# Ternary weights clipped from int32, the down weights read behind the first tiles, transposes in batches of eight, masks and bias on VectorE

**Profiler page.** One profiled execution on the slowest core, in us unless ns is written; L12 is line 12 of the kernel. 1 busy time (PEld: TensorE's weight loads), 2 busy tenths in 40 slices (PEclk: granted clock), 3 DMA queues, 4 the chain that ended last, 5 costly groups with the idle time before them and its releaser, 6 DMA issues.

```text
span 3917.9 us, 67339 instructions; the slowest of 8 cores (3886.0 to 3917.9 us)
## 1 busy us (share of the span) xinstructions
PE 3572.7 (91%) x23274; PEld 1852.5 (47%) x23340; DVE 2281.6 (58%) x3965; ACT 1654.7 (42%) x2753; POOL 0.2 (0%) x4
## 2 busy tenths in 40 slices
PE   1004999999999999999999999999999999999998
PEld 0002555555555555555555555555555555555454
DVE  5997655555555655565555655556555655556453
ACT  0001444444444444444444444444444444444343
POOL 0000000000000000000000000000000000000000
PEclk6557999999999999999999999999999999999889
DMA  7772000000000000000000000000000000000000
GB/s 239 248 244 75 17 33 33 32 18 33 33 33 17 33 33 33 30 20 33 33 33 22 29 33 33 33 17 33 33 33 23 28 33 33 33 17 33 33 12 23
DMA packets 39978, 180.72 MB, mean 46 GB/s; under 512 B 5091, under 2 KB 5092, under 8 KB 36836
## 3 DMA queue, kind: packets, MB, share of 16 engines
q1 hardware_dynamic: 39652, 176.41, 13.2%
HBM read 142.85 MB, written 33.55 MB: 45 GB/s over the span
## 4 chain that ended last, share of the span: by engine, by line
PE 91%; DVE 5%; issue 2%; DMA 2%; ACT 0%; SPq 0%; DVEq 0%; ACTq 0%
PE pF L376 23%; PE pF L440 23%; PE pF L368 23%; PE pS L354 6%; PE pF L455 3%; PE pT L333 3%; PE pT L409 2%; PE pS L393 2%; DVE stage L661 1%; DVE stage L664 1%; DVE wsums L643 1%; DMA stage<-wgT 1%; PE pF L423 1%; PE pS L356 1%; PE pT L313 1%
## 5 line engine op out<-in xcount | busy, mean ns | idle before, releaser
L440 PE MATMUL pF<-wd,hqT 128*128 128x512 fp8e4 x4096 | 995.9, 381 | 0.7 <-ACT hqT L532 0.7
L368 PE MATMUL pF<-wg,xqT 128*128 128x512 fp8e4 x4096 | 976.4, 382 | 1.4 <-ACT xqT L526 1.4
L376 PE MATMUL pF<-wu,xqT 128*128 128x512 fp8e4 x4096 | 976.4, 382 | 0.0
L761 DVE SCALAR_TENSOR_TENSOR h_sb<-pF,xst,gsb 128x512 f32<-128x512 f32 x512 | 384.4, 751 | 588.4 <-PE pF L376 588.3
L376 PEld LDWEIGHTS pF<-wu,xqT 128*128 128x128 bf16 x4096 | 392.3, 98 | 429.4 <-issue 23.2
L532 ACT ACTIVATE hqT<-pT,decode 128x512 bf16<-128x512 int16 x512 | 351.6, 687 | 545.8 <-PE pT L333 545.7
L368 PEld LDWEIGHTS pF<-wg,xqT 128*128 128x128 bf16 x4096 | 381.4, 98 | 370.4 <-issue 21.4
L590 ACT ACTIVATE gsb<-pF,xst 128x512 f32<-128x512 f32 x512 | 351.9, 687 | 483.0 <-PE pF L368 482.3
L440 PEld LDWEIGHTS pF<-wd,hqT 128*128 128x128 bf16 x4096 | 369.9, 98 | 337.3 <-issue 15.9
L565 ACT COPY expT<-pT 128x384 bf16<-128x384 bf16 (+1 forms) x512 | 241.9, 472 | 431.5 <-PE pF L423 383.6
L800 DVE TENSOR_REDUCE nmax<-pS 128x1 f32<-128x384 f32 (+1 forms) x512 | 277.6, 542 | 122.1 <-PE pS L401 107.1
(11 more groups left out here) (86 smaller groups left out, 2930.0 us busy)
## 6 DMA issues: line engine op xcount, KB each, us to landing
xb<-x SPq DMA_DIRECT2D x64, 512.0 KB, 5.0
xr<-x SPq DMA_DIRECT2D x64, 512.0 KB, 4.2
y<-xr SPq DMA_DIRECT2D x64, 512.0 KB, 2.8
stage<-wgT SPq DMA_DIRECT2D x11, 2048.0 KB, 23.4
stage<-wuT SPq DMA_DIRECT2D x11, 2048.0 KB, 10.9
stage<-wdT SPq DMA_DIRECT2D x11, 2048.0 KB, 11.3
stage<-wqkvT SPq DMA_DIRECT2D x2, 2048.0 KB, 13.8
stage<-woutT SPq DMA_DIRECT2D x1, 2048.0 KB, 24.0
```

The source lines that it names most:

```text
L368: mm = e.matmul(out=bank(2 * n + 2), lhsT=xqT[t % 2][:, k * 128:(k + 1) * 128], rhs=wg_sb[:, k, n * 512:(n + 1) * 512], start=(k == 0), st ...
L376: mm = e.matmul(out=bank(2 * n + 3), lhsT=xqT[t % 2][:, k * 128:(k + 1) * 128], rhs=wu_sb[:, k, n * 512:(n + 1) * 512], start=(k == 0), st ...
L440: e.matmul(out=bank(nb), lhsT=hqT[:, k * 128:(k + 1) * 128], rhs=wd_sb[:, k, nb * 512:(nb + 1) * 512], start=(k == 0), stop=False)
L761: e.scalar_tensor_tensor(out=h_sb[:, n * 512:(n + 1) * 512], in0=bank(2 * n + 3), scalar=xst[t % 3][:, 26:27], in1=g_sb[n % 2][:], op0=OP. ...
```

**Old kernel.**

| | before |
|---|---|
| time, median of 3 runs | 3892.34 us (3891.34 to 3894.23) |
| the profiled execution's own time | 3919.42 us |
| its span, slowest core | 3917.9 us (cores 3886.0 to 3917.9) |
| TensorE matmul busy | 3572.7 us (91%) |
| VectorE busy | 2281.6 us (58%) |
| ScalarE busy | 1654.7 us (42%) |
| DMA | 180.72 MB, 39978 packets |

**Task.**

```python
def _weight_quant(w):                       # per matrix
    scale = 1.0 / jnp.clip(jnp.mean(jnp.abs(w)), 1e-05)
    return jnp.clip(jnp.round(w * scale), -1.0, 1.0) / scale
def _act_quant(x):                          # per row
    scale = 127.0 / jnp.clip(jnp.max(jnp.abs(x), axis=-1, keepdims=True), 1e-05)
    return jnp.clip(jnp.round(x * scale), -128.0, 127.0) / scale
def _bitlinear(x, w):
    return jnp.einsum('bsi,oi->bso', _act_quant(x), _weight_quant(w))

xn  = _layernorm(x)                                            # (16, 4096, 1024)
ffn = _bitlinear(_silu(_bitlinear(xn, w_gate)) * _bitlinear(xn, w_up), w_down)   # inner 4096
# attention of xn: layer norm with ln_g, ln_b; qkv = . @ w_qkv.T; queries and keys are the same half of it,
# 8 heads of 64, rotary factors on both; keys and values of the windows before, own and after
sim  = jnp.where(mask, NEG, jnp.einsum('bwie,bwje->bwij', bq, bk))     # 128 x 384 per window and head
attn = softmax(sim) @ bv;  attention = attn @ w_out.T
y = x + attention + ffn
```

**Modification.** What it does, part by part. Weights: a piece is scaled into int32 in one pass (ScalarE for most pieces, VectorE for four), and one pass on VectorE clips it to -1 and 1 and writes fp8. ScalarE adds up most absolute values. Gate and up are loaded once and kept in their buffers, some of them inside the space of weights that are not yet written. The down matrix is read by GpSimd's queue while the first tiles run: 16 parts of 1 MB to add up in tile 0 and at the start of tile 1, then 24 rows of 0.5 MB again to scale and clip in tile 1; the first down products take each row as it comes. Transposes of h go eight to a bank, moved 1024 wide. The mask is added on VectorE ahead of the row maximum, the qkv bias on VectorE as it takes the projection from PSUM. The turned queries are moved by ScalarE, not VectorE. Scores of heads 0 and 1 stand at n = 6 and 7, and the down products are cut into twelve shares, not ten. The move of xq stands behind all eight gate moves, its transposes behind the last up products.

The diff, cut to its core:

```diff
+        loads = (("a0", 0, None), ("a1", 1, None), ("a2", 2, None), ("g0", 3, None), ("g1", 4, None),
...
+                 ("g6", 0, (Vwa, 1)), ("g7", 1, (Vwa, 2)), ("u7", 2, (Vwa, 3)),
+                 ("u1", 3, (Vwq, 1)), ("u2", 4, (Vwq, 2)), ("u3", 7, (Vwq, 3)), ("u4", 8, (Vwq, 4)),
+                 ("u5", 0, (Vwq, 5)), ("u6", 1, (Vwq, 6)), ("u0", 6, (Vwq, 7)))
...
+        on_vector = (0, 4, 8, 12)
+        N_GATE, N_ALL = 8, 16
...
+        def gpsimd_engine(e):
+            for p in range(16):
...
+                src = wdT[parts[p] * 256:(parts[p] + 1) * 256, :].rearrange("(b p) n -> p b n", p=128)
+                e.dma_start(out=part_slots[part_slot[p]].rearrange("p (b n) -> p b n", n=D),
+                            in_=src).then_inc(LdP[part_slot[p]], 16)
+            for k in range(8, 32):
+                slot, emptied = row_loads[k]
+                e.wait_ge(*emptied)
+                e.dma_start(out=row_slots[slot], in_=wdT[rows(k), :]).then_inc(LdK[slot], 16)
...
         def tensor_engine(e):
...
+            def transposed(key, pieces):
+                k = nth[key]
+                if k >= 2:
+                    e.wait_ge(St[k % 2], k // 2)
+                for c, piece in enumerate(pieces):
+                    tr = e.transpose(out=pT[k % 2][:, c * 128:(c + 1) * 128], in_=piece, identity=ident[:])
+                tr.then_inc(Tt[k % 2], 1)
...
             def project(t, half):
...
                 for k in range(8):
-                    e.matmul(out=pS[half][:], lhsT=xn2T[:, k * 128:(k + 1) * 128],
-                             rhs=wqkv_sb[:, k, cols], start=(k == 0), stop=False)
-                mm = e.matmul(out=pS[half][:], lhsT=onesrowb[:], rhs=beff[0:1, cols],
-                              start=False, stop=True)
+                    mm = e.matmul(out=pS[half][:], lhsT=xn2T[:, k * 128:(k + 1) * 128],
+                                  rhs=wqkv_sb[:, k, cols], start=(k == 0), stop=(k == 7))
...
             def scores(tp, h):
...
-                    if c == 0:
-                        mm = e.matmul(out=out[:, 0:128], lhsT=ident[:], rhs=tabs["mask0"][:],
-                                      start=False, stop=True)
-                    if c == 2:
-                        mm = e.matmul(out=out[:, 256:384], lhsT=ident[:], rhs=tabs["mask2"][:],
-                                      start=False, stop=True)
...
             def down(t, lo, hi):
...
+                    k, nb = (m // 2, m % 2) if t == 0 else (m % 32, m // 32)
+                    if t == 0 and nb == 0:
+                        e.wait_ge(Vwd, k + 1)
...
+            turn_xn(0)
+            turn_xq(0)
...
+            project(0, 0)
+            project(0, 1)
+            e.wait_ge(Vwq, N_ALL)
-            shares = [0, 7, 14, 21, 28, 34, 40, 46, 52, 58, 64]
+            shares = [0, 5, 10, 15, 20, 25, 30, 36, 42, 48, 54, 59, 64]
             for t in range(NT + 1):
                 tp = t - 1
                 for n in range(8):
-                    if tp >= 0:
-                        turn_h(tp, n)
+                    if t == 1 and n == 2:
+                        e.wait_ge(Ssd, 13)
+                        e.wait_ge(Vsd, 3)
...
+                        total(2, 16)
                     if t < NT:
                         gate(t, n)
+                    if tp >= 0 and n in (0, 1, 3, 4):
+                        turn_h(tp, (0, 1, 1, 2, 3)[n])
+                    if n >= 6 and tp >= 0:
+                        scores(tp, n - 6)
+                    if t < NT:
+                        up(t, n)
                         if n == 0:
                             turn_q(t)
-                        if n == 3 and t + 1 < NT:
+                    if t + 1 < NT:
+                        if n == 2:
                             turn_xn(t + 1)
-                        if n == 6 and t + 1 < NT:
+                        if n == 7:
                             turn_xq(t + 1)
-                    if n == 7 and tp >= 0:
-                        scores(tp, 0)
-                    if t < NT:
-                        up(t, n)
                 if tp >= 0:
-                    for s in range(10):
-                        if s <= 6:
+                    for s in range(12):
+                        down(tp, shares[s], shares[s + 1])
+                        if 1 <= s < 7:
                             scores(tp, s + 1)
-                        down(tp, shares[s], shares[s + 1])
-                        if 1 <= s <= 8:
+                        if 1 <= s < 9:
                             turn_exp(tp, s - 1)
-                        if s >= 2:
-                            values(tp, s - 2)
+                        if 3 <= s < 11:
+                            values(tp, s - 3)
+                    turn_attn(tp, 0)
                 if t + 1 < NT:
                     project(t + 1, 0)
+                    project(t + 1, 1)
                 if tp >= 0:
-                    turn_attn(tp)
-                if t + 1 < NT:
-                    project(t + 1, 1)
+                    turn_attn(tp, 1)
                 if tp >= 0:
                     output(tp)
...
         def scalar_engine(e):
...
+            def scale_piece(j):
...
+                e.activation(out=place[name].bitcast(I32), in_=place[name],
+                             func=AF.Copy, scale=wmean[:, 4 + i:5 + i]).then_inc(Ssc, 1)
...
+            def scale_row(k):
...
+                e.activation(out=row_place[k].bitcast(I32), in_=row_place[k], func=AF.Copy,
+                             scale=wmean[:, 6:7]).then_inc(Ssc, 1)
...
             for t in range(NT + 1):
                 tp = t - 1
                 for n in range(8):
...
                         e.wait_ge(Tg, 8 * t + n + 1)
                         e.activation(out=g_sb[n % 2][:], in_=bank(2 * n + 2), func=AF.Silu,
                                      scale=xst[t % 3][:, 25:26]).then_inc(Ss, 1)
-                        if n == 3 and t + 1 < NT:
-                            move_xn(t + 1)
-                        if n == 6 and t + 1 < NT:
-                            move_xq(t + 1)
+                    if tp >= 0 and n in (0, 1, 3, 4):
+                        move_h(tp, (0, 1, 1, 2, 3)[n])
+                    if n == 0 and t < NT:
+                        move_q(t)
+                    if n == 2 and t + 1 < NT:
+                        move_xn(t + 1)
...
+                if t + 1 < NT:
+                    move_xq(t + 1)
                 if tp >= 0:
-                    soften(tp, 0)
-                    for h in range(1, NH):
+                    for h in range(NH):
                         soften(tp, h)
-                        move_exp(tp, h - 1)
...
+                        if h:
+                            move_exp(tp, h - 1)
...
         def vector_engine(e):
...
+            def clip(stg, out, done, count):
...
+                e.tensor_scalar(out=out, in0=stg.bitcast(I32), scalar1=1.0, scalar2=-1.0,
+                                op0=OP.min, op1=OP.max, saturate=False).then_inc(done, 1)
...
             def row_max(tp, h):
...
+                elif len(cs) == 3:
+                    outer = out[:].rearrange("p (w n) -> p w n", n=128)[:, 0:3:2, :]
+                    chained(e.tensor_tensor(out=outer, in0=outer,
+                                            in1=mask[:].rearrange("p (w n) -> p w n", n=128),
+                                            op=OP.add))
+                settle()
+                e.tensor_reduce(out=nmax[:, h:h + 1], in_=out[:, lo:hi], axis=AX.X, op=OP.max,
                                 negate=True).then_inc(Vmax, 1)
...
+            def take_qk(t):
...
+                e.wait_ge(Tqk, t + 1)
+                e.tensor_tensor(out=by_head(qk2[:])[:, :, 0:64], in0=by_head(pS[0][:]),
+                                in1=by_head(bias[:, 0:512]), op=OP.add).then_inc(Vqk, 1)
```

More of the change, by code:

```diff
@@ L67, in host_consts @@
     jc = np.arange(WS)[None, :]
-    c["mask0"] = np.where(jc >= i, 0.0, NEGM).astype(bf16)
-    c["mask2"] = np.where(jc <= i, 0.0, NEGM).astype(bf16)
+    c["mask"] = np.concatenate([np.where(jc >= i, 0.0, NEGM), np.where(jc <= i, 0.0, NEGM)],
+                               axis=1).astype(bf16)
     c["identb"] = np.eye(128, dtype=bf16)
@@ L116, in build_nc @@
         bsbuf = sb("bsbuf", [128, 8], F32)
-        beff = sb("beff", [1, D], BF16)
+        bias = sb("bias_s", [128, D], BF16)
         tabs = {k: sb("t_" + k, [128, 128], BF16)
-                for k in ("rq0", "rq1", "rq2", "rk", "mask0", "mask2")}
+                for k in ("rq0", "rq1", "rq2", "rk")}
+        mask = sb("mask_s", [128, 256], BF16)
         wmean = sb("wmean", [128, 8], F32)
-        wsums = sb("wsums", [128, 24], F32)
+        wsums = sb("wsums", [128, 48], F32)
         wtot = sb("wtot", [1, 4], F32)
@@ L174, in build_nc @@
         LdC = S("LdC")
-        LdS = [S(f"LdS{i}") for i in range(5)]
+        LdS = [S(f"LdS{i}") for i in range(9)]
+        LdP = [S(f"LdP{i}") for i in range(6)]
```

(248 more changed lines are left out.)

494 lines of the change are left out of this document (249 added, 245 removed).

**Outcome.** The edit saved 3.9% of the run time.

| | before | after |
|---|---|---|
| time, median | 3892.52 us (3891.34 to 3894.23, 4 runs) | 3744.27 us for all 4 runs (3730.45 to 3757.02 for three of them) |
| ratio, 95% interval | | 0.9607 (0.9559 to 0.9655) |
| the profiled execution's own time, its span | 3919.42, 3917.9 us | 3731.52, 3730.0 us |
| matmul busy / VectorE / ScalarE | 91% / 58% / 42% | 93% / 64% / 46% |

The change is faster by 3.9%.

What follows compares the result with a forecast made beforehand. Up to about 345 us TensorE has nothing to do while VectorE is busy 38.83 of 40 us; after that TensorE is the limit. 3892 - 135 (opening) - 20 (steady tiles) = 3737; predicted 3735 us, between 3660 and 3800.

Steps and rivals of the forecast that it cites:

- An opening 165 us shorter: Opening: gate and up read once (40 MB, 125 us), up scaled in 27 us; first gate product at about 180, not 345 us.
- six pieces at four times a 1108 ns move, 27 us: Opening, after the last load: ScalarE scales the up matrix, each piece priced at four 1024-wide moves, 27 us.
- 30 us of stalls given back by the down weights in the first two tiles: First two tiles: 29 MB of down reads, sums and 32 scalings; first down product waits row by row, 30 us lost.
- 1.3 us per tile taken off TensorE by masks and bias: Steady tiles: sixteen mask products of 55 ns and two bias products leave TensorE, 1.3 us per tile.
- About 1 us per tile given back: Steady tiles: ScalarE moves xq after the last up product; TensorE waits about 1 us for scores of head 2.
- The four durations that the prediction adds up: Steady tiles: transposes 0.5 us, move 1108 ns, table load 1283 ns, exponential 585 ns, ending about 3.6 us after last up product.
- The rival: Steady tiles: VectorE masks lengthen each head's chain, 4 us more wait per tile, 256 us, ending at 3990 us; slower 0.04.
- 0.3 us per tile left, 20 us in all: Steady tiles: what remains of 1.3 us saved after about 1 us of waiting, times 64 about 20 us.
- the sum of 3737 us: Whole kernel: 3892 less 135 us net from the opening and 20 us from steady tiles.

**Why the prediction was right.**

The main cause of the gain is the shorter opening. The first gate product came at 171.5 us instead of 350.4 us, and after the waits of the first tiles 145 of the 156 us on the core compared (core 7) are there. The steady tiles gave almost nothing, because nearly all that TensorE saved went into a new wait.

- *An opening 165 us shorter, the first gate product at about 180 us: 125 us of loads, 27 us to scale the up matrix on ScalarE after the last load, the rest means and waits for buffers.* Right: 179 us shorter, at 171.5 us. The loads took longer than forecast: the last one landed at 140.4 us, since the transfers reached 332 GB/s from 40 to 80 us, but 264 GB/s up to 40 us, and 286 GB/s from 80 to 120 us, where loads wait until VectorE has clipped a buffer empty. The other steps took less, 31 us from there on: 5 us for the last sum and the mean, and 26 us for scalings and clips. The scaling was priced too high: six pieces at four times a 1108 ns move, 27 us; a piece took 3.70 us, so 22 us. VectorE's clips, which the forecast did not price, ended last, at 171.3 us. The Trainium skill, "ScalarE: Activation LUTs", section "What ACT_TABLE_LOAD costs", gives such an instruction 186 ns plus 0.833 ns per element, and about 93 ns more for an operand with one value per partition, as the scale is here. For 4096 elements that is an estimated 3.69 us; the trace agrees.
- *30 us of stalls given back by the down weights in the first two tiles.* Right: from the first gate product to the last addition of tile 0 it took 127.4 us instead of 93.5, 34 us more. With all of the down work ahead of the first tile the kernel took 3780 us instead of 3731.5, and tile 0 ended 47 us later, so reading down behind the first tiles is shown to be worth 47 us net. The price was not waiting alone: with down put ahead, tile 0 took 37 us less, 22 us of it idle time and 15 us because the products ran at a granted clock of 0.98 instead of 0.87, a cost that the forecast had not named.
- *What makes up the rest of the opening's gain.* With down put ahead, the first gate product still came 94 us earlier than in the kernel before. Two VectorE passes per weight piece instead of three, tried alone in the kernel before, brought it forward by 39.7 us and the time from 3891 to 3849 us. If the two add up, about 54 us remain for gate and up loaded once instead of up to twice and for sums and scalings shared with ScalarE, which were not tried by themselves.
- *1.3 us per tile taken off TensorE by masks and bias.* About right: putting the masks back on TensorE cost 0.81 us per tile (0.88 was forecast). The bias was not tried alone. In all, TensorE gave up 1.34 us of work per tile, by the sum of what the tile gained (0.07 us) and of the waits that are new (1.09 and 0.18 us).
- *About 1 us per tile given back, since ScalarE moves xq, the next tile's transposed 8-bit activations, ahead of the first exponential, and the scores of head 2 wait for that exponential.* Right, cause and size: TensorE waited 1.09 us there, and with the transposes and the move put back to where the kernel before had them, one step of the gate and up loop earlier, the wait fell to 0.27 us, the kernel took 3676 us and a tile 54.14 us. (The four durations that the prediction adds up give 3.5 us, not its 3.6; the trace has 3.86 us, against 2.77 us of other work on TensorE.) The rival, masks that lengthen each head's chain on VectorE, is out: with the masks off VectorE the wait stayed at 1.1 us.
- *0.3 us per tile left, 20 us in all.* Too much: 0.07 us per tile, 4.5 us over 61 tiles. A second wait was not foreseen, 0.18 us per tile ahead of the output products, for ScalarE's move of the second half of the attention. The last two tiles gave 6.6 us more, which no experiment took apart.

That the sum of 3737 us lies within 6 us of the 3731.5 us measured is in part luck. The opening gave 10 us more than forecast and the steady tiles 15 us less, and the 6.6 us of the last two tiles were in no term.

**What to carry to other kernels.**

An opening that ends in a full engine is worth counting by itself: what is taken off it comes once. When work is put behind the first tiles, count what those tiles then pay as well: of 84 us moved out of the way 47 were won, since the first tile waited 22 us longer and its products took 15 us more, at a lower clock.

Where one engine is full, taking work off it pays only if nothing that it waits for comes later in the same tile. Here ScalarE's move of 1.1 us, which only the next tile needs, was put ahead of the first exponential and its table load of 1.28 us, and that ate nearly all of 1.3 us. Moving it one step earlier, together with its transposes, gave 55 us.

**What the runs showed of the hardware.**

- ScalarE's sum of absolute values over 2048 f32 took 1.88 us, with a read of the accumulator of 0.19 us behind it. In a row, from 109 to 117 us after, such sums started every 2.09 us, so a 4096-wide piece took 4.2 us; VectorE's sum of one took 4.41 us.
- On VectorE a pass over 128x4096 from f32 into int32 took 2349 ns, and one from f32 into f32 2348 ns.
- The table load took 1283 ns, and the exponential started 10 ns after its end. The Trainium skill, "ScalarE: Activation LUTs", section "What ACT_TABLE_LOAD costs", adds about 1380 ns of drain to each load; this trace agrees with the load and shows no such drain: 0.02 us stand ahead of it and 0.01 us behind it.
- TensorE was idle for 20 us ahead of its first gate product after the change, and the granted clock was 0.50 there (160 to 172 us), the lower of its two levels, 1.2 of 2.4 GHz. The first eight gate products took 3.35 us, and later eights 1.89 us, with 1.00 granted from 175 to 200 us. In the kernel before, where projections and transposes ran from 340 us up to the first gate product, its first eight took 1.89 us.
